# Attention values as columns for the projection, their sums on 16 rows each, reciprocal of 128x224, and a new order in a slot

## The chip, the cores and the metric

One core of a Trainium2 chip. TensorE multiplies (PE in the rows, its weight loads PEld), VectorE (DVE) and ScalarE (ACT) read and write SBUF and PSUM, GpSimd (POOL) works on SBUF, SyncE (SP) issues transfers. Each engine takes its instructions in the written order and waits on semaphores. The metric is the device time of one execution in microseconds (us).

## The reference, cut to what matters

A decoder layer on `x` (8 images of 112 tokens, 256 channels), in float32: self attention with 16 heads of 16 channels, cross attention to 375 rows of context, and a feed-forward part with rounded weights.

```
q, k, v = split(layernorm(x) @ w_qkv + b_qkv)        # 16 heads of 16
attn = softmax(where(mask, q @ k^T * 16**-0.5, -inf))
x = x + (attn @ v) @ w_out + b_out                   # heads side by side again
x = x + cross_attention(layernorm(x), ctx, mask, Wq, Wk, Wv)
x = x + gelu(layernorm(x) @ W1t + b1) @ W2t + b2
```

## The kernel before

A first stage makes queries, keys and values of all images. Then come eight slots, `a_slot(b)`, b = 0 to 7, written out for each engine; the slot of image b holds parts of three images. On TensorE: the scores S0 to S3 of image b (`scores`, for the row maxima; 4 heads each), the transposed scores T0 to T3 of image b-1 (`scores_t`), which ScalarE turns into probabilities `pt_s` (`probs`), the products with the values of image b-1 in two halves (`values`), and the rest of image b-2. Behind slot 7 a written list mixes images 6 and 7 with the first images of the cross attention; then follow cross-attention slots and the feed-forward part.

The weighted values of an image take this way. `values` (L1192 on) has 17 weight columns per head, 16 channels and a column of ones that gives the softmax sum, and writes four heads at PSUM partitions 0, 32, 64, 96 of bank `OV`; products at different quarters overlap on TensorE. ScalarE copies the bank (`values_out`, L548). `values_to_rows` (4 transposes) brings tokens to the partitions, bank `OP`. VectorE's `divide` (L853) takes the reciprocal of 16 sums per token and multiplies 112x256. `heads_to_columns` (2 transposes) turns it back, bank `SMALL`. ScalarE (`heads_out`) and VectorE (`heads_low`) make a high and a low part from it, and `project` multiplies them by `w_out`; `residual` adds the result to `x` and takes statistics.

What orders the work: a score bank is free for the next group when VectorE's `row_max` has read it, so S2 waits for the maximum of S0, S3 for that of S1, and the next slot's S0 and S1 for those of S2 and S3. T2 and T3 wait for the probabilities of T0 and T1. `shift_to_columns` transposes the maxima of all groups; its remainder (`shift_low`) is needed by T0 of the next slot. GpSimd rounds the feed-forward weights during the slots, after `weight_totals` has given it the thresholds, and takes the roots for the second layernorm.

The code starts and stops its quarter-wide products in `values`, and each engine's order stands in its `a_slot` and in the list behind the slots' loop.

## Time and profile before

| | us |
|---|---|
| median of 3 runs | 154.28 (154.16 to 155.15) |
| the profiled execution's own time | 153.75 |
| its span, first to last instruction | 151.9 |
| TensorE busy / VectorE / ScalarE / GpSimd | 144.1 / 102.9 / 78.0 / 74.3 |
| TensorE's granted clock, mean | 1.000 of full speed |

The time is that of a whole execution; the span leaves 1.85 us around the instructions. A timeline row merges neighbours of one kind: start, length from the first start to the last end, engine, line, operation, output<-inputs with sizes, and the count. Matmuls overlap, so the length of a row is more than the time to the next row's start; the starts tell what TensorE needs. A float32 product is two records, a bfloat16 product or a transpose one.

### The profile page before, as it was taken

Reading aid. Unit: us, or ns where it says so; the run is one execution under the profiler, and the core shown is the slowest. Engines: PE = TensorE matmul, PEld = TensorE weight load, DVE = VectorE, ACT = ScalarE, POOL = GpSimd, SP = SyncE. Lnnn points to the kernel's source line nnn. Section 1 sums busy time; section 2 is a strip of 40 time slices with the busy share of each in tenths; the row PEclk is TensorE's granted clock in tenths of the full one; section 3 lists DMA queues with packets and bytes.
Section 4 is the critical chain, followed back from the end, with each engine's and each line's share of the span. In section 5 each row is a group of like instructions: output and inputs, shape, how many; then the busy total and the mean of one; then the engine's idle time right before and its main releaser. Section 6 shows DMA issues by size and latency. Waiting matters only on the chain.

```text
span 151.9 us, 3827 instructions
## 1 busy us (share of the span) xinstructions
PE 144.1 (95%) x1427; PEld 123.7 (81%) x1427; DVE 102.9 (68%) x260; ACT 78.0 (51%) x176; POOL 74.3 (49%) x111
## 2 busy tenths in 40 slices
PE   6989989869999999999999999999999999999893
PEld 2458959758988989989877988988889988989792
DVE  0569985799857768769746675767577478649721
ACT  0687588615546455454637334443447977159200
POOL 3307462799210899997999967115510133010000
PEclk9999999999999999999999999999999999999999
DMA  4999747899996698733333100210011100030011
GB/s 112 356 307 360 262 124 180 305 231 231 223 212 146 202 259 200 262 132 132 131 130 136 59 0 0 63 35 15 15 30 30 35 2 0 4 101 35 0 69 69
DMA packets 11882, 19.73 MB, mean 130 GB/s; under 512 B 1972, under 2 KB 8820, under 8 KB 11608
## 3 DMA queue, kind: packets, MB, share of 16 engines
q1 hardware_dynamic: 11128, 18.53, 42.9%
q10 hardware_dynamic: 704, 0.90, 2.1%
q8 instruction: 11, 0.18, 0.5%
q0 software_dynamic: 32, 0.07, 0.1%
q14 instruction: 7, 0.06, 0.1%
HBM read 12.15 MB, written 0.92 MB: 86 GB/s over the span
## 4 chain that ended last, share of the span: by engine, by line
PE 71%; DVE 13%; DMA 4%; ACT 4%; issue 3%; POOL 2%; SPq 1%; ACTq 0%; DVEq 0%
PE bank L1069 12%; PE bank L1085 10%; PE bank L1161 7%; PE bank L1351 7%; PE bank L1308 7%; PE bank L1199 5%; DMA wk_s<-wk 4%; PE bank L1369 4%; PE bank L1188 4%; PE bank L1362 3%; DVE nmax L849 3%; PE bank L1177 3%; PE bank L1207 2%; POOL part_s L410 2%; PE bank L1297 2%
## 5 line engine op out<-in xcount | busy, mean ns | idle before, releaser
L557 ACT ACTIVATE pt_s<-bank 112x448 f32<-112x448 f32 x32 | 16.5, 542 | 15.8 <-PE bank L1188 15.7
L849 DVE TENSOR_REDUCE nmax<-bank 112x4 f32<-112x448 f32 x32 | 18.3, 615 | 0.4 <-PE bank L1177 0.4
L456 POOL TENSOR_TENSOR x_s<-x_s,b_s 112x256 f32<-112x256 f32 x8 | 5.8, 728 | 21.7 <-DVE x_s L927 16.2
L371 POOL TENSOR_SCALAR low_s<-w_s,thr 128x512 f32<-128x512 f32 x8 | 12.6, 1581 | 5.3 <-DMA k_st<-part_s 5.3
L689 DVE BATCH_NORM_STATS2 stats<-x_s 112x6 f32<-112x256 f32 x24 | 9.6, 422 | 6.1 <-DMA x_s<-x 5.6
L372 POOL TENSOR_SCALAR w_s<-w_s,thr 128x512 f32<-128x512 f32 x8 | 12.6, 1571 | 0.0
L410 POOL TENSOR_TENSOR part_s<-rest_s,part_s 128x448 bf16<-128x448 f32 x8 | 8.3, 1038 | 8.3 <-ACT part_s L479 8.3
L1161 PE MATMUL bank<-k_st,q_st 96*112 96x112 bf16 x128 | 11.9, 215 | 0.4 <-issue 0.4
L1308 PE MATMUL bank<-p2t_s,ctx_r 125*128 125x112 f32 x96 | 12.0, 275 | 0.0
L1161 PE MATMUL bank<-q_st,k_st 96*112 96x112 bf16 x128 | 11.9, 215 | 0.0
L1188 PE MATMUL bank<-ms_s,sel_s 128*112 128x112 bf16 x128 | 11.9, 215 | 0.0
L627 ACT ACTIVATE h_s<-bank,b_s 128x448 f32<-128x448 f32 x16 | 10.2, 637 | 2.7 <-PE bank L1351 2.6
L1069 PE MATMUL bank<-ctx_t,tt_s 128*112 128x375 f32 x32 | 11.5, 481 | 0.0
L947 DVE TENSOR_TENSOR hl_s<-h_s,hh_s 128x448 fp32r<-128x448 f32 x14 | 8.6, 622 | 4.3 <-ACT hh_s L639 4.1
L1308 PEld LDWEIGHTS bank<-p2t_s,ctx_r 125*128 125x128 f32 x96 | 11.4, 192 | 0.0
L1161 PEld LDWEIGHTS bank<-k_st,q_st 96*112 96x112 bf16 x128 | 10.2, 131 | 0.8 <-issue 0.8
L1177 PE MATMUL bank<-band_s,eyeb_s 112*112 112x188 bf16 x64 | 10.6, 247 | 0.0
L374 POOL TENSOR_TENSOR w_r<-w_s,low_s 128x512 fp32r<-128x512 f32 x8 | 10.2, 1278 | 0.7
L1161 PEld LDWEIGHTS bank<-q_st,k_st 96*112 96x112 bf16 x128 | 9.9, 131 | 0.0
L1362 PE MATMUL bank<-w_r,hh_s 128*128 128x256 f32 x56 | 9.5, 289 | 0.4 <-ACT hh_s L639 0.3
L1351 PE MATMUL bank<-xh_t,w_r 128*128 128x448 f32 x32 | 9.8, 386 | 0.0
L1199 PE MATMUL bank<-pt_s,v_s 112*17 112x112 f32 x256 | 9.2, 262 | 0.1
(138 smaller groups left out, 366.0 us busy)
## 6 DMA issues: line engine op xcount, KB each, us to landing
ctx_t<-ctx_cols SPq DMA_DIRECT2D x4, 750.0 KB, 17.8
ctx_r<-ctx_rows SPq DMA_DIRECT2D x4, 750.0 KB
w_s<-w_t SPq DMA_DIRECT2D x2, 1024.0 KB, 8.4
q_st<-part_s SPq DMA_DIRECT2D x12, 112.0 KB, 4.1
k_st<-part_s SPq DMA_DIRECT2D x12, 112.0 KB, 3.6
q_st<-part_s SPq DMA_DIRECT2D x6, 224.0 KB, 5.6
k_st<-part_s SPq DMA_DIRECT2D x6, 224.0 KB, 7.2
x_s<-x SPq DMA_DIRECT2D x2, 448.0 KB, 6.5
```

What stands on the lines that cost most here:

```text
L371: pool.tensor_scalar(low_s[:, c % 2, :], wf[:, sl], thr[:, 2, i:i + 1], None, ALU.is_lt).then_inc(low_ok, 1)
L557: act.activation(pt_s[:, g, :, :], banks[2 + g % 2][0:S, 0:GH * S].rearrange("p (h s) -> p h s", h=GH), ACT.Exp, scale=DH ** -0.5).then_in ...
L849: dve.tensor_reduce(nmax[:, b % 2, GH * g:GH * g + GH], banks[score_bank(b, g)][0:S, 0:GH * S].rearrange("p (h s) -> p h s", h=GH), AX.X, ...
L1069: mm = pe.matmul(out, lhs(k), rhs(k), start=(k == 0), stop=(k == KD - 1))
L1085: mm = pe.matmul(out, left[a](k), right[b](k), start=(i == 0 and k == 0), stop=(i == 2 and k == KD - 1))
L1161: pe.matmul(banks[bank][0:S, S * i:S * i + S], of_head(left, b, GH * g + i), of_head(right, b, GH * g + i), start=(i == 0), stop=False)
L1177: mm = pe.matmul(heads[:, :, a:a + EDGE], eyeb_s[0:S, 0:S], band_s[:, a:a + EDGE].unsqueeze(1).to_broadcast([S, GH, EDGE]), start=False, s ...
L1188: mm = pe.matmul(banks[2 + g % 2][0:S, S * i:S * i + S], sel_s[:, GH * g + i, :], ms_s[:, b % 2, :], start=False, stop=(i == GH - 1))
L1199: mm = pe.matmul(banks[OV][QUAD * i:QUAD * i + DH + 1, S * g:S * g + S], v_s[:, b, GH * g + i, :], pt_s[:, g, i, :], start=True, stop=True)
L1308: mm = pe.matmul(banks[YY][:, S * m:S * m + S], ctx_r[:, b * CC + c, P * m:P * m + P], p2t_s[:, c, :], start=(c == 0), stop=(c == CC - 1))
L1351: mm = pe.matmul(banks[HIDDEN_BANK[n]][:, 0:HT], w1_r[:, k, P * f:P * f + P], part[:, k, HT * h:HT * h + HT], start=(k == 0 and j == 0), s ...
L1362: pe.matmul(banks[OUT[j % 4]][:, 0:D], hh_s[:, f, P * j:P * j + P], w2_r[:, f, :], start=(f == 0), stop=False)
```

## The change

The values of an image now leave `values` already as the projection wants them. In `v_s` each pair of heads lies as 16 channels, 16 zeros, 16 channels. The first 32 of these columns are the weights for the even head, the last 32 those for the odd head, and the two products accumulate on the same 32 partitions; so one quarter holds two heads' channels side by side. `sum_s` (16 ones, 16 zeros, 16 ones) does the same for the softmax sums, which then stand on 16 rows for each head, at the columns behind. `divide` takes the reciprocal of 128x224 sums (2 blocks of 112 tokens on 128 partitions) and multiplies 128x224 from bank `OV` into bank `SMALL`. Gone are `values_out`, `values_to_rows`, `heads_to_columns` and the product that cleared the bank. The head order of queries and keys is permuted on the host to match. The value bias lies in the last image's part of `x1_s`, and three fills of GpSimd move ahead of its first weight work.

In the slot, `project(b-2)` moves from the end to between the halves of `values(b-1)`, and `residual(b-2)` from the start of the next slot into this one; `heads_out` stands before the last group of probabilities; `weight_totals` moves from the end of slot 2 to the start of slot 3. Behind slot 7 the list is reordered.

```diff
-        v_s = sb("v_s", [S, B, NH, DH + 1])
+        v_s = sb("v_s", [S, B, NH // 2, 3, DH])
+        sum_s = sb("sum_s", [S, 3, DH])
         nmax = sb("nmax", [S, 2, NH])
         pt_s = sb("pt_s", [S, NG, GH, S])
-        ov_s = sb("ov_s", [P, NG, S])
-        rec_s = sb("rec_s", [S, NH])
-        o_s = sb("o_s", [S, D])
...
+            den_s = sb("den_s", [P, KD * S], F32, slots)
...
+            pool.memset(sum_s[:, 0::2, :], 1.0).then_inc(vones_ok, 1)
+            pool.memset(sum_s[:, 1, :], 0.0).then_inc(vones_ok, 1)
+            pool.memset(v_s[:, :, :, 1, :], 0.0).then_inc(vones_ok, 1)
...
-            def values_out(b):
-                act.wait_ge(pv_ok, NG * b + NG)
-                after(act, op_ok, b)
-                act.copy(ov_s[:], banks[OV][:, 0:NG * S].rearrange("p (g s) -> p g s", g=NG)).then_inc(ov_ok, 1)
...
             def a_slot(b):
-                if b >= 2:
-                    values_out(b - 2)
                 if b >= 1:
-                    for g in range(NG):
+                    for g in range(NG - 1):
                         probs(b - 1, g)
                 if b >= 2:
                     heads_out(b - 2)
+                if b >= 1:
+                    probs(b - 1, NG - 1)
                 shift_out(b)
...
-                dve.tensor_tensor(v_s[:, b, :, 0:DH],
-                                  banks[V_BANK[b]][0:S, 0:D].rearrange("p (h d) -> p h d", h=NH),
-                                  bv_s[:].rearrange("p (h d) -> p h d", h=NH), ALU.add).then_inc(v_ok, 1)
+                dve.tensor_tensor(v_s[:, b, :, 0::2, :],
+                                  banks[V_BANK[b]][0:S, 0:D].rearrange("p (c t d) -> p c t d", t=2, d=DH),
+                                  bv_s.rearrange("p (c t d) -> p c t d", t=2, d=DH), ALU.add).then_inc(v_ok, 1)
...
             def divide(b):
-                dve.wait_ge(op_ok, b + 1)
-                after(dve, otp_ok, b)
-                o = banks[OP][0:S, :].rearrange("p (h d) -> p h d", d=QUAD)
-                dve.reciprocal(rec_s[:], o[:, :, DH]).then_inc(rec_ok, 1)
-                dve.wait_ge(rec_ok, b + 1)
-                dve.tensor_tensor(o_s[:].rearrange("p (h d) -> p h d", h=NH), o[:, :, 0:DH],
-                                  rec_s[:].unsqueeze(2).to_broadcast([S, NH, DH]), ALU.mult).then_inc(o_ok, 1)
+                dve.wait_ge(pv_ok, NG * b + NG)
+                after(dve, otl_ok, b)
+                dve.reciprocal(den_s[:], banks[OV][:, KD * S:2 * KD * S]).then_inc(den_ok, 1)
+                dve.wait_ge(den_ok, b + 1)
+                dve.tensor_tensor(banks[SMALL][:, 0:KD * S], banks[OV][:, 0:KD * S], den_s[:], ALU.mult).then_inc(o_ok, 1)
...
-                if b >= 3:
-                    residual(b - 3)
+                if b == 3:
+                    weight_totals()
                 row_max(b, 0)
                 if b == B - 2:
                     spread(1, 0)
                 row_max(b, 1)
+                if b >= 2:
+                    divide(b - 2)
                 if b == 1:
                     weight_sum(1, 0)
+                row_max(b, 2)
                 if b >= 2:
-                    divide(b - 2)
-                row_max(b, 2)
+                    heads_low(b - 2)
                 row_max(b, 3)
                 if b == 0:
                     add_value_bias(B - 2)
...
                 if b == 1:
                     weight_sum(1, 1)
                 if b >= 2:
-                    heads_low(b - 2)
-                if b == 2:
-                    weight_totals()
+                    residual(b - 2)
                 if b == B - 1:
                     norm_rows(0)
                 shift_low(b)
...
                 pe.wait_ge(exp_ok, NG * b + 2 * pair + 2)
                 if pair == 0:
-                    after(pe, ov_ok, b)
-                for g in (2 * pair, 2 * pair + 1):
-                    for i in range(GH):
-                        mm = pe.matmul(banks[OV][QUAD * i:QUAD * i + DH + 1, S * g:S * g + S], v_s[:, b, GH * g + i, :],
-                                       pt_s[:, g, i, :], start=True, stop=True)
+                    after(pe, o_ok, b)
+                for odd in range(2):
+                    g = 2 * pair + odd
+                    for n, left in ((pair, lambda i: v_s[:, b, GH * pair + i, odd:odd + 2, :]),
+                                    (KD + pair, lambda i: sum_s[:, odd:odd + 2, :])):
+                        for i in range(GH):
+                            mm = pe.matmul(banks[OV][QUAD * i:QUAD * i + QUAD, S * n:S * n + S],
+                                           left(i).rearrange("p c d -> p (c d)"), pt_s[:, g, i, :],
+                                           start=(odd == 0 and n == pair), stop=(odd == 1 and n > pair))
                     mm.then_inc(pv_ok, 1)
-
-            def values_to_rows(b):
-                pe.wait_ge(ov_ok, b + 1)
-                after(pe, o_ok, b)
-                for g in range(NG):
-                    mm = pe.transpose(banks[OP][0:S, P * g:P * g + P], ov_s[:, g, :], eye_s[:])
-                mm.then_inc(op_ok, 1)
-
-            def heads_to_columns(b):
-                pe.wait_ge(o_ok, b + 1)
-                if b == 0:
-                    pe.wait_ge(ms_ok, 1)
-                for k in range(KD):
-                    mm = pe.transpose(banks[SMALL][:, S * k:S * k + S], o_s[:, P * k:P * k + P], eye_s[0:S, 0:S])
-                mm.then_inc(otp_ok, 1)
 
             def shift_to_columns(b):
                 pe.wait_ge(max_ok, NG * (b + 1))
-                after(pe, o_ok, b - 1)
+                after(pe, ms_ok, b)
                 pe.transpose(shift_bank(b), nmax[:, b % 2, :], eye_s[0:S, 0:S]).then_inc(mt_ok, 1)
...
-                if b >= 2:
-                    values_to_rows(b - 2)
                 scores(b, 2)
                 if b >= 1:
                     scores_t(b - 1, 2)
                 scores(b, 3)
                 if b >= 1:
                     scores_t(b - 1, 3)
-                if b >= 2:
-                    heads_to_columns(b - 2)
-                if b >= 1:
-                    values(b - 1, 0)
                 if b == 0:
-                    clear_values_bank()
+                    pe.wait_ge(v_ok, 5)
                     pe.wait_ge(r1_ok, 8)
                     value_rows(B - 2)
                     value_rows(B - 1)
-                if b == 2:
-                    weight_sums()
+                if b >= 1:
+                    values(b - 1, 0)
+                if b >= 2:
+                    project(b - 2)
                 shift_to_columns(b)
                 if b >= 1:
                     values(b - 1, 1)
-                if b >= 2:
-                    project(b - 2)
+                if b == 2:
+                    weight_sums()
...
             scores_t(B - 1, 1)
-            values_to_rows(B - 2)
             queries(0)
-            heads_to_columns(B - 2)
             scores_t(B - 1, 2)
-            values(B - 1, 0)
+            project(B - 2)
+            scores_t(B - 1, 3)
             cross_scores(0)
             norm_to_columns(1)
-            project(B - 2)
-            scores_t(B - 1, 3)
+            values(B - 1, 0)
+            values(B - 1, 1)
             queries(1)
-            values(B - 1, 1)
             pe.wait_ge(exp_ok, NG * B)
+            norm_to_columns(2)
             probs_to_columns(0)
             cross_scores(1)
-            values_to_rows(B - 1)
-            norm_to_columns(2)
+            project(B - 1)
             weighted_context(0)
-            heads_to_columns(B - 1)
             queries(2)
             cross_project(0)
-            project(B - 1)
```

TensorE in slot 2, from the last transposed score group (`ms_s,sel_s`) on. Before, with `heads_to_columns` (`eye_s,o_s`), the halves of `values` (`pt_s,v_s`), the weight sums, the shift transpose (`eye_s,nmax`) and the start of the projection (`wout_h,ot_h`):

```order
L1188 MATMUL bank<-ms_s,sel_s 112x112 x4
L1215 MATMUL bank<-eye_s,o_s 128x112 [waits ms_ok,o_ok]
L1215 MATMUL bank<-eye_s,o_s 128x112
L1199 MATMUL bank<-pt_s,v_s 17x112 [waits ov_ok,exp_ok]
L1199 MATMUL bank<-pt_s,v_s 17x112 x7
L1236 MATMUL bank<-wsum,ones_s 128x4 [waits ones_ok,ws_ok]
L1221 MATMUL bank<-eye_s,nmax 16x112 [waits o_ok,max_ok]
L1199 MATMUL bank<-pt_s,v_s 17x112 [waits exp_ok]
L1199 MATMUL bank<-pt_s,v_s 17x112 x7
L1085 MATMUL bank<-wout_h,ot_h 112x256 [waits wol_ok,thr_sum,ot_ok]
L1085 MATMUL bank<-wout_h,ot_h 112x256
```

And now:

```order
L1174 MATMUL bank<-ms_s,sel_s 112x112 x4
L1188 MATMUL bank<-pt_s,v_s 32x112 [waits o_ok,exp_ok]
L1188 MATMUL bank<-pt_s,v_s 32x112 x3
L1188 MATMUL bank<-pt_s,sum_s 32x112 x4
L1188 MATMUL bank<-pt_s,v_s 32x112 x4
L1188 MATMUL bank<-pt_s,sum_s 32x112 x4
L1076 MATMUL bank<-wout_h,ot_h 112x256 [waits wol_ok,ot_ok]
L1076 MATMUL bank<-wout_h,ot_h 112x256
L1076 MATMUL bank<-wout_l,ot_h 112x256 x2
L1076 MATMUL bank<-wout_h,ot_l 112x256 [waits otl_ok]
L1076 MATMUL bank<-wout_h,ot_l 112x256
L1196 MATMUL bank<-eye_s,nmax 16x112 [waits ms_ok,max_ok]
```

The two transposes are gone, each half has 16 products with 32 columns, the first half waits for `o_ok` (VectorE's multiply) in place of `ov_ok` (ScalarE's copy), and the projection stands ahead of the shift transpose.

VectorE, slot 3, from its first row maximum (`nmax`) on. Before, with the division (`rec_s`, `o_s`), the remainder (`ot_l`), the shift's remainder (`ms_s`) and the residual (`x_s<-bank,x_s`):

```order
L849 TENSOR_REDUCE nmax<-bank 112x4 [waits mt_ok,s_ok]
L849 TENSOR_REDUCE nmax<-bank 112x4 [waits s_ok]
L857 RECIPROCAL rec_s<-bank 112x16 [waits otp_ok,op_ok]
L859 TENSOR_TENSOR o_s<-bank,rec_s 112x256 [waits rec_ok]
L849 TENSOR_REDUCE nmax<-bank 112x4 [waits s_ok] x2
L829 TENSOR_TENSOR ot_l<-bank,ot_h 128x224 [waits ot_ok,ao_ok]
L842 TENSOR_TENSOR ms_s<-bank,ms_s 16x112 [waits st_p,hi_ok]
L873 TENSOR_TENSOR x_s<-bank,x_s 112x256 [waits xb_ok,ao_ok]
L689 BN_STATS stats<-x_s 112x6 [waits x1_ok]
```

And now (the division is `den_s` and `bank<-bank,den_s`):

```order
L843 TENSOR_REDUCE nmax<-bank 112x4 [waits mt_ok,s_ok]
L843 TENSOR_REDUCE nmax<-bank 112x4 [waits s_ok]
L850 RECIPROCAL den_s<-bank 128x224 [waits otl_ok,pv_ok]
L852 TENSOR_TENSOR bank<-bank,den_s 128x224 [waits den_ok]
L843 TENSOR_REDUCE nmax<-bank 112x4 [waits s_ok]
L823 TENSOR_TENSOR ot_l<-bank,ot_h 128x224 [waits ot_ok,ao_ok]
L843 TENSOR_REDUCE nmax<-bank 112x4 [waits s_ok]
L865 TENSOR_TENSOR x_s<-bank,x_s 112x256 [waits xb_ok,ao_ok]
L683 BN_STATS stats<-x_s 112x6 [waits x1_ok]
L836 TENSOR_TENSOR ms_s<-bank,ms_s 16x112 [waits st_p,hi_ok]
```

The division keeps its place behind the second maximum but has 224 elements in both operations and waits for `pv_ok`, the products themselves; the remainder moves ahead of the fourth maximum, and the residual from behind the shift's remainder to ahead of it.

## Rows read from the trace of the kernel before

**Rows 1.** The page, part 1: busy us (share of the span) and instructions.

```profile
PE 144.1 (95%) x1427; PEld 123.7 (81%) x1427; DVE 102.9 (68%) x260; ACT 78.0 (51%) x176; POOL 74.3 (49%) x111
```

**Rows 2.** Stretch of the cross attention: length, busy us (instructions) of PE, PEld, DVE, ACT, POOL.

```profile
90.00:100.00 10.00, 10.00 (x75) 8.47 (x74) 6.76 (x20) 4.05 (x12) 4.91 (x17) 1.00 0.09 25
```

**Rows 3.** TensorE timeline, one attention slot: start us, us, line, operation, output<-inputs.

```profile
56.38 0.37 PE L1161 MATMUL bank<-k_st,q_st 96*112 96x112 bf16 x4
56.59 0.33 PE L1177 MATMUL bank<-band_s,eyeb_s 112*112 112x188 bf16 x2
...
57.96 0.60 PE L1207 MATMUL bank<-eye_s,ov_s 128*112 128x128 f32 x4
58.40 0.37 PE L1161 MATMUL bank<-k_st,q_st 96*112 96x112 bf16 x4
...
59.97 0.37 PE L1215 MATMUL bank<-eye_s,o_s 112*128 112x112 f32 x2
60.27 0.58 PE L1199 MATMUL bank<-pt_s,v_s 112*17 112x112 f32 x16
...
60.97 0.58 PE L1199 MATMUL bank<-pt_s,v_s 112*17 112x112 f32 x16
61.48 0.49 PE L1085 MATMUL bank<-wout_h,ot_h 128*112 128x256 f32 x2
...
62.28 0.37 PE L1161 MATMUL bank<-k_st,q_st 96*112 96x112 bf16 x4
```

**Rows 4.** VectorE timeline of that slot and the next, one row of ScalarE.

```profile
56.58 0.42 DVE L873 TENSOR_TENSOR x_s<-bank,x_s 112x256 f32<-112x256 f32 x1 [0.74 <-PE bank L1085]
...
57.39 1.14 DVE L849 TENSOR_REDUCE nmax<-bank 112x4 f32<-112x448 f32 x2
58.60 0.26 DVE L857 RECIPROCAL rec_s<-bank 112x16 f32<-112x16 f32 x1
58.89 0.42 DVE L859 TENSOR_TENSOR o_s<-bank,rec_s 112x256 f32<-112x256 f32 x1
59.23 1.15 DVE L849 TENSOR_REDUCE nmax<-bank 112x4 f32<-112x448 f32 x2
61.05 0.39 DVE L829 TENSOR_TENSOR ot_l<-bank,ot_h 128x224 fp32r<-128x224 f32 x1 [0.67 <-ACT ot_h L564]
...
63.80 0.37 DVE L695 BATCH_NORM_AGGREGATE mv<-stats 112x2 f32<-112x6 f32 x4
...
60.61 0.34 ACT L564 CAST ot_h<-bank 128x224 fp32r<-128x224 f32 x1
```

**Rows 5.** Quarter-wide products: timeline of loads, then groups by form (mean ns).

```profile
60.27 0.33 PEld L1199 LDWEIGHTS bank<-pt_s,v_s 112*17 112x17 f32 x16
...
L1308 PEld LDWEIGHTS bank<-p2t_s,ctx_r 125*128 125x128 f32 x96 | 11.4, 192 | 0.0
...
L1199 PE MATMUL bank<-pt_s,v_s 112*17 112x112 f32 x256 | 9.2, 262 | 0.1
...
L1199 PEld LDWEIGHTS bank<-pt_s,v_s 112*17 112x17 f32 x256 | 5.2, 97 | 2.0 <-ACT pt_s L557 0.3
```

**Rows 6.** Reciprocals of each line: count, duration ns min/median/max.

```profile
L857 DVE RECIPROCAL rec_s<-bank x8: 244/258/259, 40.7 to 84.8; 112x16 f32<-112x16 f32 x8
...
L921 DVE RECIPROCAL rec_s<-red_s x8: 146/164/165, 81.5 to 116.6; 112x1 f32<-112x1 f32 x8
...
L778 DVE RECIPROCAL root<-root x2: 160/169/178, 7.8 to 14.7; 112x4 f32<-112x4 f32 x2
```

**Rows 7.** TensorE timeline: first product behind slot 7, first behind the transition.

```profile
74.08 0.36 PE L1275 MATMUL bank<-eye_s,xr_s 112*128 112x112 f32 x2
...
88.68 0.48 PE L1297 MATMUL bank<-eye_s,p_s 112*125 112x112 f32 x3
```

**Rows 8.** GpSimd timeline at the start, idle time and releaser in brackets.

```profile
6.23 1.41 POOL L405 TENSOR_TENSOR wl_s<-wqkv_s,wh_s 128x256 fp32r<-128x256 f32 x2 [4.20 <-ACT wh_s L483]
...
12.67 0.33 POOL L414 MEMSET v_s<- 112x128 f32 x1
```

48 lines of the change are left out of this document (21 added, 27 removed).

## The prediction

> **What bounds the kernel now.** I read the page's first part, then TensorE's timeline over one attention slot, VectorE's and ScalarE's over the same stretch, then the groups by form. TensorE is busy 95% of the span, and 10.00 of 10.00 us in a stretch of the cross attention [rows 1, 2]: time that it loses in the attention slots does not come back later. One slot (number 5 of 0 to 7) runs from 56.38 to 62.28 us, 5.90 us, without a gap [rows 3]. Its parts: S0, S1, T0, T1 (scores and transposed scores of head groups 0 and 1) 1.58 us to 57.96; `values_to_rows` 0.44 to 58.40; the other four 1.57 to 59.97; `heads_to_columns` with the switch to quarter-wide products 0.30 to 60.27; the first `values` half and the shift transpose 0.70 to 60.97; the second half 0.51 to 61.48, so the shift is 0.19; the projection 0.80. VectorE in that slot waits for others: residual and statistics take 0.81 us to the next start, two reductions 1.21, the division 0.63, two more reductions as much as the first two, a remainder 0.39: 4.25 us of work and one small operation more [rows 4]. It has over 1 us to spare, and no product waits for it.
>
> **The change, part by part, on TensorE.** Removed per image are `values_to_rows`, 0.44 us, and `heads_to_columns`, 0.20 us of the 0.30: I leave 0.10 for the switch, as the neighbours stay of another shape. Added are 8 products per half: four groups of four now, each with 32 weight columns, where there were two with 17. Each product is two records, so 16 records become 32. A half's 16 records stretch over 0.58 us, the last lasting 0.26, so they start 0.021 us apart [rows 3, 5]. That gives 0.51 + 16 x 0.021 = 0.85 us for a half, the lower price. The upper: a weight load takes 97 ns with 17 columns and 192 with 128 [rows 5], 0.86 ns per column, so a load of 32 takes 13 ns more. If loads set the pace, at (0.33 - 0.10)/15 = 0.0155 us now (0.33 is how long 16 of them stretch, the last lasting 0.10), they come every 0.0285, and a half takes 31 x 0.0285 + 0.19 = 1.07, cut to 1.05. I take 0.95, in the middle: rows of neither kind have 32 columns. A half then costs 0.44 more, and a slot's TensorE work is 5.90 - 0.64 + 0.88 = 6.14 us. So the products that replace the transposes already cost more than these did.
>
> Here the Trainium skill, page "TensorE: Matmul & The Clock Gate", section "LDWEIGHTS (loading the stationary operand)", says that a load takes its number of columns over 1.2 in ns: 27 ns for 32 columns and 14 for 17. By that, 32 serial loads are an estimated 0.85 us and the half 1.04, which is the upper price again; the rows' 0.86 ns per column agree with its 0.83.
>
> **On VectorE.** The reciprocal goes from 16 elements per partition to 224. All rows of this kind: 1 element 164 ns (median), 4 elements 169, 16 elements 258 [rows 6]. An ordinary operation of this engine on 128x224 takes 0.39 us (`ot_l`, [rows 4]), about 1 ns per element beyond its start, by which 16 elements would cost 12 ns more than 4; the rows show 89 more, 7.4 ns per element. From 16 on: 258 + 208 x s. With s = 7.4 it is 1.80 us; from the longest of one and the shortest of the other (259 and 160) s = 8.25 and 1.97; from 1 to 16 elements s = 6.3 and 1.56; and if only strided reading made the 16 dear, 0.39. I take 1.75, near the slope between the two largest rows, and keep 0.39 and 1.97 for the range. The multiply of 128x224 I take at 0.39, like `ot_l`; that it writes PSUM no row shows, and it may be some hundredths more.
>
> The Trainium skill, page "VectorE: DVE Perf Modes", section "Walkthrough: the 8-slice pipeline in each mode", has the reciprocal as an iterated divide with a repeat count of 8. At one step per cycle of its 0.96 GHz that is an estimated 1.87 us for 224 elements plus the start; the rows' 7.4 ns per element agree with its 8.3 nearly, and it speaks against this change.
>
> **Where that lies.** The division stands between reductions 1 and 2 of the slot, and TensorE's first `values` half now waits for it (`o_ok`), since the bank is read by the division itself and no longer emptied by ScalarE's copy. One slot from its start: S0 ends at 0.54 (56.59 + 0.33 - 56.38); 0.05 later VectorE starts; two reductions to the next start 1.21 [rows 4]; the reciprocal starts at 1.80 and ends at 3.55; a gap of 0.03 as now; the multiply ends at 3.97; TensorE starts at 4.03. It was there at 1.58 + 1.57 + 0.10 = 3.25, so it waits 0.78. Then: half 0.95 to 4.98, projection 0.80 to 5.78, shift 0.19 to 5.97, half 0.95 to 6.92. Behind the multiply VectorE has reduction 2, the remainder (whose ScalarE copy of 0.34 [rows 4] fits beside it) and reduction 3, done by 5.55, before the shift needs them. So a slot takes 6.92 us, 1.02 more, in a ring that starts and ends at S0. The wait appears once the reciprocal costs over 3.25 - (1.80 + 0.03 + 0.39 + 0.06) = 0.97 us.
>
> **The sum.** Slot 1 has no division: 2 x 0.44 = +0.88. Slots 2 to 7: 6 x 1.02 = +6.1. In slot 6 the four aggregates, 0.3 us between two reductions [rows 4], were covered and now lie in the ring: +0.3. Slot 7 ended at 74.08 and the transition into the cross attention at 88.68 [rows 7], 14.6 us. There two images' transposes go (-1.28) and image 7's halves grow (+0.88). Its two divisions stand in VectorE's row ahead of what TensorE needs. Counted from the end of slot 7: VectorE, through with residual, normalised rows and shift remainder, starts the division of image 6 at about 0.55 and ends it at 2.7; TensorE waited 0.3 for the normalised rows, has done two score groups, the queries and a third group by 2.6, and starts `project(6)` at 3.1; the last third of that needs the remainder, which has the mask ahead of it, and comes 0.4 late. Further on `norm_to_columns(3)` waits about 0.6, and `project(7)` about 1.2, as `cross_max(1)` stands between its multiply and its remainder. Together 3.0 of waits, less some 0.7 that TensorE waits in this stretch now (14.6 less its products at the rates of rows 3, an estimate): +1.9. Together +9.2. The profiled execution took 153.75 us, so 163.0; the median of before is 0.5 above that, so I stay at **163.0** for either.
>
> At nothing I cost: ScalarE's copy of the values (it lay beside the projection, and no product waits for ScalarE in the slot); GpSimd's three fills ahead of the weights, 1,072 elements. At the 2.5 ns per element of the strided fill of 128 (0.33 us) they are 2.7 us, inside the 4.20 us for which GpSimd waits there [rows 8]; beyond that each us would delay the first weight remainders. Also the one clearing product that goes, the value bias now read from the last image's row, and `weight_sums` with its wait for the first residual, which comes over 0.5 us earlier. The thresholds come at most 3 us later to GpSimd (0.88 + 1.02 and a slot's turn), whose rounding of the weights is wanted by TensorE only behind the cross attention.
>
> **Rivals.**
> 1. The forecast, a slow reciprocal in the ring: with 1.56 and 0.85 a slot is 6.53 and the sum about +6.3 (160.0); with 1.97 and 1.05 it is 7.34 and about +12 (165.8). Chance 0.82.
> 2. The reciprocal costs what other operations do. For it: the two small rows differ by 5 ns only. Against: 16 elements. No wait in the ring, the slot is TensorE's 6.14 us: 0.88 + 6 x 0.24 - 1.28 + 0.88 + about 1 for the later order = +2.9, 156.6 (155.3 to 158.2 over the prices of a half). Chance 0.11.
> 3. Not slower: cheap reciprocal and quarter-wide products that come as fast as the loads do now, 0.0155 us. A half is then 0.51 + 16 x 0.0155 = 0.76, a slot 5.76, and the sum about 0.50 - 0.84 - 0.78 + 1 = -0.1: 153.6. It decides only below 0.83 us per half and below 0.97 us of reciprocal, both together; the pitch of 0.021 speaks against it. Chance 0.05.
> 4. Worse than the forecast's upper end, if writing PSUM from VectorE were slow too: over 166.8. Chance 0.02.
>
> **Numbers.** The range 157.5 to 166.8 takes the forecast's 160 to 165.8 and reaches to rival 2; the forecast alone is 160 to 166. About 1% (1.5 us) is what can be told from no change. Slower by over 1% (above 155.8): forecast, most of rival 2, rival 4: 0.92. Within: rival 3's larger part and the lowest of rival 2: 0.05. Faster: 0.03.
>
> **What would show it.** The reciprocal's row: 1.6 to 2.0 us, eight of them. TensorE's slots of about 6.9 us with one gap of 0.8 ahead of the first half, released by VectorE's multiply; halves of 0.85 to 1.05 with 32 records. The cross attention from image 2 on as dense as now. I am wrong if the reciprocal is under 1 us, if the gap is elsewhere, or if the slot is long without a gap.

## The result, and the profile after

The changed kernel takes 162.09 us (median of 4 runs, 161.85 to 162.69) beside 154.34 for the kernel before on the same chip: ratio 1.0497, 95% interval 1.0449 to 1.0545. The forecast was 163.0, slower. The profiled execution took 162.24 us with a span of 160.4, 8.5 more than before. In some executions of the kernels with a long stop of TensorE (see the experiments) its granted clock falls behind that stop, and the ratios leave these executions out, but for f2, where it falls in every one, and for one execution each of e1 and e2.

The page of the changed kernel, parts 1 and 4 ([rows 1] has the first line of before):

```profile
PE 146.9 (92%) x1634; PEld 125.7 (78%) x1634; DVE 113.0 (70%) x260; ACT 74.1 (46%) x168; POOL 75.2 (47%) x113
...
PE 67%; DVE 21%; issue 5%; ACT 4%; POOL 2%; DVEq 0%; POOLq 0%
```

TensorE is busy 2.8 us more (146.9 for 144.1) and yet only 92% of the span, where it was 95%: the larger part of the 8.5 us is time in which it waits. VectorE has 10.1 us more work. "issue 5%" is time on the chain for which the profile shows no wait; before it was 3%.

TensorE in slot 5, the same slot as in [rows 3]; columns are start, us, engine, line, operation, output<-inputs, count, and in brackets idle time and releaser:

```profile
60.45 0.41 PE L1147 MATMUL bank<-k_st,q_st 96*112 96x112 bf16 x4
...
63.48 0.37 PE L1174 MATMUL bank<-ms_s,sel_s 128*112 128x112 bf16 x4
64.27 0.40 PE L1188 MATMUL bank<-pt_s,v_s 112*32 112x112 f32 x8 [0.41 <-DVE bank L852]
64.46 0.40 PE L1188 MATMUL bank<-pt_s,sum_s 112*32 112x112 f32 x8
...
65.17 0.49 PE L1076 MATMUL bank<-wout_h,ot_h 128*112 128x256 f32 x2
...
65.96 0.26 PE L1196 MATMUL bank<-eye_s,nmax 112*16 112x112 f32 x1
66.16 0.40 PE L1188 MATMUL bank<-pt_s,v_s 112*32 112x112 f32 x8
...
67.06 0.41 PE L1147 MATMUL bank<-k_st,q_st 96*112 96x112 bf16 x4
```

The slot runs from 60.45 to 67.06, 6.61 us (5.90 before). Ahead of the first half of `values` TensorE is idle for 0.41 us until VectorE's multiply (L852) is done. The half itself goes from 64.27 to 65.17, 0.90 us; its 8-record rows start 0.19 apart, 0.024 us per record. VectorE in the same slot (to be read beside [rows 4]):

```profile
61.07 1.16 DVE L843 TENSOR_REDUCE nmax<-bank 112x4 f32<-112x448 f32 x2 [0.33 <-PE bank L1163]
62.14 1.55 DVE L850 RECIPROCAL den_s<-bank 128x224 f32<-128x224 f32 x1
63.72 0.40 DVE L852 TENSOR_TENSOR bank<-bank,den_s 128x224 f32<-128x224 f32 x1
...
64.60 0.39 DVE L823 TENSOR_TENSOR ot_l<-bank,ot_h 128x224 fp32r<-128x224 f32 x1
```

The reciprocal takes 1.55 us where it took 0.26, and the multiply begins 0.03 us behind it. Over all eight images (count, duration in ns, minimum/median/maximum), and the loads of the sums' products by form:

```profile
L850 DVE RECIPROCAL den_s<-bank x8: 1540/1547/1557, 41.0 to 89.3; 128x224 f32<-128x224 f32 x8
```

```profile
L1188 PEld LDWEIGHTS bank<-pt_s,sum_s 112*32 112x32 f32 x256 | 7.4, 110 | 0.0
```

Two rows have nothing that answers to them before. In slots 3 and 4 TensorE stops for 0.97 and 0.67 us ahead of a product of the third transposed group, and the profile names no releaser but "issue":

```profile
49.70 0.26 PE L1174 MATMUL bank<-ms_s,sel_s 128*112 128x112 bf16 x1 [0.97 <-issue]
...
56.62 0.31 PE L1174 MATMUL bank<-ms_s,sel_s 128*112 128x112 bf16 x3 [0.67 <-issue]
```

Where the 8.5 us lie, from the starts of the slots' first products in the two traces (us from one slot's start to the next):

| slot | 1 | 2 | 3 | 4 | 5 | 6 | 7 | behind slot 7, to the first `p_s` product of image 1 |
|---|---|---|---|---|---|---|---|---|
| before | 4.69 | 6.17 | 5.90 | 5.89 | 5.90 | 5.90 | 5.90 | 14.60 |
| after | 5.34 | 6.85 | 7.30 | 6.97 | 6.61 | 6.88 | 7.77 | 15.71 |

That is 7.4 us in the slots and 1.1 behind them; what comes ahead (+0.26) and behind (-0.24) cancels. The 7.77 of slot 7 holds a wait of 1.08 us for the normalised rows (`xr_s`), with which the transition begins:

```profile
81.71 0.38 PE L1247 MATMUL bank<-eye_s,xr_s 112*128 112x112 f32 x2 [1.08 <-DVE xr_s L723]
```

A part of it has a cause of its own, to be seen in VectorE's and GpSimd's rows of that moment:

```profile
80.47 1.10 DVE L723 TENSOR_SCALAR xr_s<-x_s,mv,root 112x256 f32<-112x256 f32 x1
...
83.79 0.34 DVE L830 TENSOR_SCALAR mask_i<-mask_i 112x375 f32<-112x375 int32 x1
...
84.67 1.44 DVE L723 TENSOR_SCALAR xr_s<-x_s,mv,root 112x256 f32<-112x256 f32 x1
```

```profile
80.15 1.26 POOL L373 TENSOR_TENSOR w_r<-w_s,low_s 128x512 fp32r<-128x512 f32 x1
...
82.98 1.62 POOL L371 TENSOR_SCALAR w_s<-w_s,thr 128x512 f32<-128x512 f32 x1
84.68 1.28 POOL L373 TENSOR_TENSOR w_r<-w_s,low_s 128x512 fp32r<-128x512 f32 x1
```

`xr_s` takes 1.10 and 1.44 us where its median over the eight images is 0.41. Both times it runs beside GpSimd's TENSOR_TENSOR of 128x512 and ends 0.15 us behind it, 81.57 for 81.41 and 86.11 for 85.96. `mask_i`, an operation of the same kind, takes 0.34 beside GpSimd's TENSOR_SCALAR. Before, `mask_i` was the one beside the TENSOR_TENSOR:

```profile
75.08 1.04 DVE L836 TENSOR_SCALAR mask_i<-mask_i 112x375 f32<-112x375 int32 x1
```

```profile
74.63 1.28 POOL L374 TENSOR_TENSOR w_r<-w_s,low_s 128x512 fp32r<-128x512 f32 x1
```

`mask_i` took 1.04 us there and ended 0.21 us behind it. The first `xr_s` of that kernel, beside a TENSOR_SCALAR, took 0.66 (from 73.16).

### The profile page after: what moved, and what is told of

The parts are those of the page before. It is cut to its first block, busy times and chain, and to the rows that moved or that the text cites. A ratio compares the mean times of both kernels' runs of the same rounds, so it can differ in the third digit from the quotient of the medians.

```text
span 160.4 us, 4222 instructions
## 1 busy us (share of the span) xinstructions
PE 146.9 (92%) x1634; PEld 125.7 (78%) x1634; DVE 113.0 (70%) x260; ACT 74.1 (46%) x168; POOL 75.2 (47%) x113
## 4 chain that ended last, share of the span: by engine, by line
PE 67%; DVE 21%; issue 5%; ACT 4%; POOL 2%; DVEq 0%; POOLq 0%
PE bank L1060 11%; PE bank L1076 11%; PE bank L1188 9%; PE bank L1280 7%; PE bank L1111 5%; PE bank L1147 5%; PE bank L1341 4%; PE bank L1323 4%; DVE nmax L843 4%; DVE den_s L850 4%; PE bank L1334 3%; DVE hl_s L939 3%; PE bank L1174 2%; PE bank L1163 2%; PE bank L1269 2%
## 5 line engine op out<-in xcount | busy, mean ns | idle before, releaser
L843 DVE TENSOR_REDUCE nmax<-bank 112x4 f32<-112x448 f32 x32 | 18.9, 615 | 2.5 <-PE bank L1163 2.5
L1188 PE MATMUL bank<-pt_s,v_s 112*32 112x112 f32 x256 | 12.4, 265 | 1.9 <-DVE bank L852 1.9
L850 DVE RECIPROCAL den_s<-bank 128x224 f32<-128x224 f32 x8 | 12.4, 1548 | 0.0
L1188 PE MATMUL bank<-pt_s,sum_s 112*32 112x112 f32 x256 | 12.1, 259 | 0.0
L623 ACT ACTIVATE h_s<-bank,b_s 128x448 f32<-128x448 f32 x16 | 10.1, 636 | 2.6 <-PE bank L1323 2.6
L1174 PEld LDWEIGHTS bank<-ms_s,sel_s 128*112 128x112 bf16 x128 | 9.3, 131 | 1.9 <-issue 1.9
L1147 PEld LDWEIGHTS bank<-k_st,q_st 96*112 96x112 bf16 x128 | 9.5, 131 | 1.4 <-issue 0.9
```

What stands on the lines that cost most here:

```text
L843: dve.tensor_reduce(nmax[:, b % 2, GH * g:GH * g + GH], banks[score_bank(b, g)][0:S, 0:GH * S].rearrange("p (h s) -> p h s", h=GH), AX.X, ...
L850: dve.reciprocal(den_s[:], banks[OV][:, KD * S:2 * KD * S]).then_inc(den_ok, 1)
L1147: pe.matmul(banks[bank][0:S, S * i:S * i + S], of_head(left, b, GH * g + i), of_head(right, b, GH * g + i), start=(i == 0), stop=False)
L1174: mm = pe.matmul(banks[2 + g % 2][0:S, S * i:S * i + S], sel_s[:, GH * g + i, :], ms_s[:, b % 2, :], start=False, stop=(i == GH - 1))
L1188: mm = pe.matmul(banks[OV][QUAD * i:QUAD * i + QUAD, S * n:S * n + S], left(i).rearrange("p c d -> p (c d)"), pt_s[:, g, i, :], start=(odd ...
```

## The experiments

Twelve kernels. Ratios are against the kernel before on the same chip, with their 95% interval; slot lengths are read from TensorE's timeline as above. The table has them together; e1, e2, e4 and h3 leave out or change a part of the computation, as said with each.

| kernel | ratio | slots 1 to 6, us |
|---|---|---|
| changed kernel | 1.0497 (1.0449 to 1.0545) | 5.34 6.85 7.30 6.97 6.61 6.88 |
| e1: copy for the reciprocal | 1.0351 (1.0272 to 1.0429) | 5.34 6.37 8.18 6.13 6.72 6.13 |
| e2: reciprocal of half the columns | 1.0327 (1.0218 to 1.0436) | 5.34 6.39 9.84 6.14 6.14 6.17 |
| e3: before, with a reciprocal of 224 | 1.0479 (1.0417 to 1.0540) | 4.80 6.92 6.85 6.86 6.85 6.94 |
| e4: without the products for the sums | 1.0107 (1.0051 to 1.0162) | 4.73 6.19 5.82 5.93 5.93 6.19 |
| f1: context loads later | 1.0498 (1.0461 to 1.0535) | 5.33 6.87 9.64 6.62 6.62 6.87 |
| f2: reciprocal twice | 1.1579 (1.1531 to 1.1628) | 5.33 9.81 8.71 9.70 9.72 9.97 |
| f4: two banks, shift last | 1.0345 (1.0313 to 1.0376) | 5.11 6.33 9.42 6.21 6.96 6.46 |
| f5: 16 weight columns | one run, 163.7 us | 5.34 6.86 9.38 6.62 6.62 6.88 |
| h1: 48 products more at the start | 1.0538 (1.0478 to 1.0597) | 5.33 6.87 6.59 7.82 6.61 6.88 |
| h2: 104 products more at the start | 1.0546 (1.0448 to 1.0643) | 5.34 6.98 6.61 8.47 6.62 6.87 |
| h3: second weights' load later | 1.0448 (1.0391 to 1.0506) | 5.34 6.86 6.59 6.63 6.61 6.88 |
| h4: f4 and 104 products more | 1.0298 (1.0229 to 1.0367) | 5.11 6.32 6.12 6.20 6.50 6.46 |

A "stop without a semaphore" is a stop of TensorE like those of slots 3 and 4 above, for which the profile names no releaser but "issue". The slots of e2, f1, f4 and f5 come from profiled executions in which TensorE's clock fell behind such a stop (the 9.4 to 9.8 of slot 3), as shown below.

### Is the wait the reciprocal's? (e1, e2, e3, f2)

e1, against the changed kernel:

```diff
-                dve.reciprocal(den_s[:], banks[OV][:, KD * S:2 * KD * S]).then_inc(den_ok, 1)
+                dve.tensor_copy(den_s[:], banks[OV][:, KD * S:2 * KD * S]).then_inc(den_ok, 1)
```

> VectorE copies the 128x224 sums instead of taking their reciprocal (0.4 us for 1.55); the division's result is left out. Ring theory (a slot is as long as S0, two reductions, reciprocal, multiply, half, projection, shift, half): the wait ahead of the first half goes in every slot, a slot falls from 6.61 to the 6.04 us of TensorE's own work, the list behind slot 7 loses its 1 us waits, and the whole comes to 156 to 157.5 us. Rival (the added products alone are the loss, the reciprocal lies beside them): 161.5 to 162.5, as the changed kernel.

e2, reciprocal of the first 112 columns, used for both blocks:

```diff
-                dve.reciprocal(den_s[:], banks[OV][:, KD * S:2 * KD * S]).then_inc(den_ok, 1)
+                dve.reciprocal(den_s[:, 0:S], banks[OV][:, KD * S:KD * S + S]).then_inc(den_ok, 1)
...
-                dve.tensor_tensor(banks[SMALL][:, 0:KD * S], banks[OV][:, 0:KD * S], den_s[:], ALU.mult).then_inc(o_ok, 1)
+                dve.tensor_tensor(wide_s(SMALL), wide_s(OV), den_s[:, 0:S].unsqueeze(1).to_broadcast([P, KD, S]), ALU.mult).then_inc(o_ok, 1)
```

> Reciprocal of 112 of the 224 columns, used for both blocks of tokens (the second block's own sums are left out). From 258 ns at 16 and 1,547 at 224 elements, 6.2 ns each, it takes 0.85 us, under the 0.97 at which the ring starts to wait. Ring theory: no wait ahead of the first half, a slot of 6.04 us and a whole within 0.5 us of the kernel with the copy. Rival (every ns of the reciprocal costs a ns, no threshold): 0.45 us per slot and division more than the copy, so over 3 us above it.

Measured: 1.0351 and 1.0327, medians 160.0 and 160.5 us; the executions with the clock at full speed throughout took 158.89 and 159.41 (e1) and 158.24 (e2, one only). The copy takes 381 ns (median), the half reciprocal 848:

```profile
L853 DVE RECIPROCAL den_s<-bank x8: 840/848/857, 40.8 to 87.6; 128x112 f32<-128x112 f32 x8
```

In neither does TensorE wait ahead of the first half, and slots 4 and 6 of e1 and 4 to 6 of e2 take 6.13 to 6.17 us. So at 0.85 us the reciprocal is hidden and at 1.55 it costs 6.61 - 6.13 = 0.48 us per slot: the waiting starts at about 1.55 - 0.48 = 1.07 us of reciprocal, where 0.97 was worked out, and some 6.14 is TensorE's own work in a slot, 0.1 more than the 6.04 expected here. But e1's total lay between what the two theories expected. Its stop without a semaphore had grown from 0.97 to 1.86 us, and a second stood in slot 5:

```profile
49.71 0.26 PE L1174 MATMUL bank<-ms_s,sel_s 128*112 128x112 bf16 x1 [1.86 <-issue]
...
62.45 0.36 PE L1174 MATMUL bank<-ms_s,sel_s 128*112 128x112 bf16 x3 [0.38 <-issue]
```

A part of what the ring gave back was lost to something that is no part of the ring: slots 3 and 5 are 2.05 and 0.59 us over 6.13, and without that the profiled execution would have taken 156.8 us, inside what was expected. Behind slot 7 the expectation held only in part. The wait for the normalised rows falls from 1.08 to 0.38 us, where `xr_s` takes 0.40 again (beside a TENSOR_SCALAR):

```profile
79.05 0.38 PE L1247 MATMUL bank<-eye_s,xr_s 112*128 112x112 f32 x2 [0.38 <-DVE xr_s L723]
```

The 1.05 us ahead of the last third of `project(7)` stay at 1.04 in e1 and in e2: they belong to the new order, in which the remainder `ot_l` stands behind `cross_max(1)`, and not to the reciprocal. From the start of slot 1 to the first `p_s` product of image 1 the changed kernel takes 63.43 us and e1 60.90 (54.95 before); less the stops (1.05 and 2.64) that is 62.38 and 58.26. By this estimate the reciprocal and what hangs on it cost 4.1 us (0.7 of it the stretched `xr_s`), the products and the new order 3.3, and the stops 1.05.

e3, the kernel before with a reciprocal of 14 columns per head, 224 in all, the rest unchanged (and the first slot's buffers arranged for it):

```diff
-                dve.reciprocal(rec_s[:], o[:, :, DH]).then_inc(rec_ok, 1)
+                dve.reciprocal(rec_s[:], o[:, :, DH - 13:DH + 1]).then_inc(rec_ok, 1)
```

> The kernel before, in which the reciprocal takes 14 columns per head (224 elements) in place of the one that it needs; nothing else changes. Ring theory: it has 0.7 us of cover in a slot there (from its start at 58.60 to heads_to_columns at 59.97 less the multiply), so 1.3 us more of it make TensorE wait about 0.7 for the multiply and again up to 0.3 for the last maximum ahead of the shift transpose: 6.6 to 6.9 us per slot, 159 to 161 us in all. Rival (only the added products cost): 154 to 155, as before.

Measured: 161.7 us, 1.0479. VectorE's row and TensorE's, in slot 5:

```profile
61.76 1.56 DVE L860 RECIPROCAL rec_s<-bank 112x224 f32<-112x224 f32 x1
```

```profile
63.84 0.41 PE L1218 MATMUL bank<-eye_s,o_s 112*128 112x112 f32 x2 [0.54 <-DVE o_s L862]
```

The slots take 6.85 us, as expected: by the starts `heads_to_columns` comes 0.71 us later (0.54 of it idle) and the shift transpose, which waits for VectorE's later reductions, another 0.21. The large reciprocal alone costs the kernel before as much as the whole change. The total passed the upper end of what was expected, 161, because two more divisions stand behind slot 7: that stretch grew by 2.1 us (waits of 1.23 and 0.58 for the same multiply).

f2, each reciprocal twice:

```diff
                 dve.reciprocal(den_s[:], banks[OV][:, KD * S:2 * KD * S]).then_inc(den_ok, 1)
-                dve.wait_ge(den_ok, b + 1)
+                dve.wait_ge(den_ok, 2 * b + 1)
+                dve.reciprocal(den_s[:], banks[OV][:, KD * S:2 * KD * S]).then_inc(den_ok, 1)
+                dve.wait_ge(den_ok, 2 * b + 2)
```

> The changed kernel with each reciprocal of 128x224 done twice, one behind the other. If the reciprocal is in the ring of every slot, each slot from 2 to 7 grows by 1.55 + 0.03 us; in slots 3 and 4, whose stops without a semaphore now take the place of the wait, by 1.0 and 1.3 only; 8.7 us there, and 1 to 3 us more behind slot 7, where two divisions stand: 171.8 to 174. If VectorE had time to spare in the slots, less than half of that: under 167.

Measured: 178.65 us, 1.1579, over the 174 that was the most expected. The wait is what was worked out: 0.41 + 1.58 = 1.99 us, and TensorE's row has 2.00. The rest is the clock. The stretches of slot 5 (length; busy us of PE, PEld, DVE, ACT, POOL; granted clock, DMA share, GB/s):

```profile
72.65 0.40 PE L1190 MATMUL bank<-pt_s,v_s 112*32 112x112 f32 x8 [2.00 <-DVE bank L854]
```

```profile
70.00:72.00 2.00, 0.65 (x12) 0.52 (x9) 1.97 (x2) 0.44 (x1) 0.00 (x0) 1.00 0.31 124
72.00:74.00 2.00, 1.35 (x33) 1.05 (x33) 1.88 (x5) 0.79 (x2) 0.00 (x0) 0.78 0.32 132
74.00:76.00 2.00, 2.00 (x15) 1.60 (x19) 0.41 (x1) 0.23 (x1) 0.00 (x0) 0.50 0.33 135
76.00:78.00 2.00, 2.00 (x49) 1.83 (x42) 1.13 (x4) 0.02 (x1) 0.00 (x0) 0.87 0.30 126
```

After the wait of 2.00 us TensorE runs at 0.50 of full speed (1.2 for 2.4 GHz, the lower of its two levels) for some 3 us. Slot 5 is 9.72 us, 3.11 more than in the changed kernel, of which the second reciprocal is 1.58 and the clock the other 1.5. The longer reciprocal confirms the ring, and shows that a wait can cost more than its length.

### What do the products themselves cost? (e4, f5)

e4 takes the products for the sums away and the reciprocal of the values instead, so the division is by something else:

```diff
-                    for n, left in ((pair, lambda i: v_s[:, b, GH * pair + i, odd:odd + 2, :]),
-                                    (KD + pair, lambda i: sum_s[:, odd:odd + 2, :])):
+                    for n, left in ((pair, lambda i: v_s[:, b, GH * pair + i, odd:odd + 2, :]),):
...
-                dve.reciprocal(den_s[:], banks[OV][:, KD * S:2 * KD * S]).then_inc(den_ok, 1)
+                dve.reciprocal(den_s[:], banks[OV][:, 0:KD * S]).then_inc(den_ok, 1)
```

> The changed kernel without the eight products per half that make the sums; the reciprocal is taken of the values themselves, so the softmax sums are left out. Each half falls from 0.90 to about 0.52 us. Ring theory: both halves lie in the ring, so a slot falls by 2 x 0.38 to 5.85 us and the whole by 8 x 0.76 = 6.1 to about 156; the wait ahead of the first half stays at 0.4 or more. Rival (the wait alone sets the slot's length and the halves lie beside it): 160 or more.

Measured: 155.9 us, 1.0107, 6 us less than the changed kernel. The reciprocal is as long as there, and TensorE still waits 0.41 to 0.50 us ahead of the first half (0.76 in slot 6); but a half takes 0.52 us for 0.90, and 6.61 - 2 x 0.38 = 5.85. Slots 4 and 5 take 5.93, where the wait is 0.50. So both halves lie in the ring. That the total met the 156 expected is in part luck: a slot gives back 0.68 us and not 0.76, and no stop without a semaphore is left, which is worth another 1.05.

f5 gives the even heads' products 16 weight columns in place of 32 (the odd heads' come first):

```diff
-                for odd in range(2):
+                for odd in (1, 0):
...
-                            mm = pe.matmul(banks[OV][QUAD * i:QUAD * i + QUAD, S * n:S * n + S],
-                                           left(i).rearrange("p c d -> p (c d)"), pt_s[:, g, i, :],
-                                           start=(odd == 0 and n == pair), stop=(odd == 1 and n > pair))
+                            mm = pe.matmul(banks[OV][QUAD * i:QUAD * i + DH * (1 + odd), S * n:S * n + S],
+                                           left(i)[:, 0:1 + odd].rearrange("p c d -> p (c d)"), pt_s[:, g, i, :],
+                                           start=(odd == 1 and n == pair), stop=(odd == 0 and n > pair))
```

> The changed kernel, where the products of the even heads have 16 weight columns in place of 32 (they come second and add to the first 16 rows; the odd heads' come first with 32 columns). If loads set the pace of the quarter-wide products, a half gets shorter by 16 records x 0.5 x 16 columns x 0.86 ns, 0.1 us, to 0.80 us, and the loads of 16 columns take about 97 ns for 110. If the products themselves set it, a half stays at 0.90 us. Time within 1 us of 162 either way.

```profile
58.97 0.40 PE L1188 MATMUL bank<-pt_s,v_s 112*32 112x112 f32 x8 [0.41 <-DVE bank L852]
...
59.35 0.40 PE L1188 MATMUL bank<-pt_s,v_s 112*16 112x112 f32 x8
...
59.87 0.37 PE L1076 MATMUL bank<-wout_h,ot_h 128*112 128x256 f32 x1
```

```profile
L1188 PEld LDWEIGHTS bank<-pt_s,sum_s 112*32 112x32 f32 x128 | 3.9, 114 | 0.0
...
L1188 PEld LDWEIGHTS bank<-pt_s,sum_s 112*16 112x16 f32 x128 | 3.7, 100 | 0.0
```

The loads take 100 ns in place of 114, and the half still lasts from 58.97 to 59.87, 0.90 us: halving the width of half the loads leaves the half as it was, so the width does not set the pace of these products (0.80 was expected if it did). The one execution took 163.7 us, more than expected, with a stop of 1.55 us without a semaphore and the clock at 0.50 behind it.

### What are the stops without a semaphore? (f1, h1, h2, h3)

Theory at first: the context's loads, which start at 48.9 us, delay TensorE's instructions. f1 holds them back:

```diff
             sp.wait_ge(vp_ok, B)
+            sp.wait_ge(max_ok, NG * 6)
             for c in range(4):
```

> The changed kernel, with the eight loads of the context held back until the last row maximum of slot 5, so they start near 67 us in place of 49 us. Theory that TensorE's stops without a semaphore (0.97 us at 49.70, 0.67 us at 56.62) come from these transfers: both go, slots 3 and 4 take 6.6 us as slot 5 does, together 1.0 us less; the time is 161.0, or about 161.5 if a smaller stop appears behind 67 us. Rival, that they belong to the place in the program: both stay, 162.1.

```profile
50.50 0.26 PE L1175 MATMUL bank<-ms_s,sel_s 128*112 128x112 bf16 x1 [1.81 <-issue]
```

```profile
49.00:51.00 2.00, 0.50 (x8) 0.50 (x9) 1.28 (x3) 0.21 (x1) 1.62 (x2) 1.00 0.00 0
51.00:53.00 2.00, 2.00 (x43) 1.61 (x42) 0.92 (x2) 1.11 (x3) 1.92 (x2) 0.74 0.04 8
53.00:55.00 2.00, 2.00 (x19) 1.60 (x22) 0.59 (x2) 0.24 (x1) 2.00 (x2) 0.50 0.01 4
```

The first stop did not go, it is 1.81 us now, while the DMA engines move nothing (0 GB/s in that stretch). The second did go. So for the first stop this theory fell. The profiled execution took 164.39 us with the clock at 0.50 behind the stop; two of the six stayed at full clock, at 161.25 and 162.12.

What all these stops have in common is their count. Counting TensorE's products from the start of the execution to the moment of a stop (the count is behind PE's busy time):

```profile
0.00:48.72 48.72, 44.12 (x460) 35.29 (x460) 35.48 (x81) 25.73 (x53) 23.69 (x37) 1.00 0.91 238
```

```profile
0.00:47.85 47.85, 43.15 (x460) 34.83 (x460) 34.42 (x83) 25.69 (x53) 23.73 (x37) 1.00 0.92 242
0.00:62.07 62.07, 55.51 (x712) 45.74 (x712) 43.15 (x103) 30.78 (x65) 35.71 (x46) 1.00 0.88 229
```

The next product is 461 in the changed kernel, e1, e2, f1, f4 and f5, and 713, 252 further, for the later ones of e1 and f4; the second stop of the changed kernel stands ahead of product 586 by the records, 125 further.
```profile
q8 instruction: 13, 0.21, 0.6%
```

13 packets of together 0.21 MB are 16 KB each, or 64 bytes for each of 256 instructions, and 1634 products with 1634 loads are 12.8 times 256; before it were 11 packets for 2854. Read in stretches of a quarter of a us, the trace of the changed kernel has the packet ahead of the first stop at 47.0 to 47.25 us, and TensorE goes on at 49.70; in f1 it is at 47.75 to 48.0 and 50.50, in e1 at 47.0 to 47.25 and 49.71. New theory: TensorE has used up a block of its instructions and waits for the next, with which it goes on some 2.6 us after the packet; and the packet waits behind the transfers that fill the DMA engines until 47 us.

The Trainium skill, page "Runtime: NRT & Kernel Launch", section "Instruction fetch mechanics", says that an engine's instructions are a first-in first-out store refilled in 16 KiB blocks of 256, by a DMA queue of the engine's own, and calls the cost of crossing a block mostly hidden. The trace agrees on the block; of the 13 packets of a kernel one or two stood ahead of a stop, and there the crossing cost up to 2.02 us (e2), so it was not hidden.

h1 and h2 move the edges of the blocks without touching anything behind the start: the 24 warm-up products of 448 columns become 72 of 149, or 128 of 84.

```diff
-WARM = 24
+WARM = 72
...
-                    pe.matmul(banks[bank][:, 0:HT], warm_s[:, 0:P], warm_s, start=True, stop=True)
+                    pe.matmul(banks[bank][:, 0:149], warm_s[:, 0:P], warm_s[:, 0:149], start=True, stop=True)
```

> The changed kernel with 48 more products ahead of everything: the 24 warm-up products of 448 columns are 72 of 149, the same columns in all. In five kernels so far TensorE's stop stands ahead of its 461st product (counting from the start), and further ones 126 to 127 or 252 to 253 products on; the queue named instruction moved 13 packets of 16 KB. Theory, TensorE waits for the next block of its instructions, 128 products with their loads: the stop moves 48 products towards the start of the kernel, to the ones that were the 413th, at about 45.8 us, and is not at the third score group of slot 3 any more. Its length is open between 0.8 and 3 us, since these blocks are asked for 48 products earlier too; 162 to 165 us. Rival, something else at that place of the program: the stop stays at the third transposed group of slot 3.

> The changed kernel with 104 more products ahead of everything: 128 warm-up products of 84 columns with 32 weight columns in place of 24 of 448. With blocks of 128 products the edges of the blocks then stand 24 products later in the program than now. Theory: the block that arrives at 49.7 us is wanted 24 products later, which TensorE reaches at 48.7 + 1.2 = 49.9, so the stop of 0.97 us goes or is under 0.3, and the one of 0.67 moves or goes: 160.6 to 161.4 us. Rival, that more instructions alone are what costs: 163 and more.

```profile
60.23 0.28 PE L1188 MATMUL bank<-pt_s,v_s 112*32 112x112 f32 x1 [0.93 <-issue]
```

```profile
0.00:60.00 60.00, 53.89 (x712) 48.14 (x712) 44.64 (x98) 29.92 (x63) 34.28 (x45) 1.00 0.88 233
```

```profile
58.47 0.28 PE L1188 MATMUL bank<-pt_s,v_s 112*32 112x112 f32 x1 [1.57 <-issue]
```

```profile
0.00:58.20 58.20, 51.37 (x713) 45.61 (x713) 43.53 (x95) 29.65 (x62) 32.73 (x44) 1.00 0.89 237
```

Measured: 162.45 and 163.12 us, 1.0538 and 1.0546. In both the stop at the third transposed group of slot 3 is gone, and slot 3 takes 6.59 and 6.61 us. What stop there is stands in the second half of `values` in slot 4 (0.93 us) and in the first half of slot 4 (1.57 us): other places of the program, but again ahead of product 713 or 714 of the execution. That the stops belong to the count and not to the place is shown by this. Two things came out otherwise than expected: h1 has no stop at its product 461 at all (its packet moved at 41.75 us already), and in h2 the later stop is 1.57 us where the changed kernel had 0.67, so that the time came out 1.7 us above the upper end of what was expected and met the number of the rival (163, more instructions alone). The trace speaks against that rival: slot 1 starts as early as in the changed kernel (33.76 for 33.99), and slots 3 and 5 take 6.61 and 6.62. Those later blocks move while the context's loads fill the DMA engines, and f1, where these loads are held back, has no stop at that count.

h3 takes 1 MB out of the transfers ahead of the first stop:

```diff
-                if unit == 0:
-                    ffn_weights(1)
...
             sp.wait_ge(vp_ok, B)
+            sp.wait_ge(max_ok, NG * 5)
+            ffn_weights(1)
             for c in range(4):
...
-                dve.wait_ge(ld_w[i], 16)
+                dve.wait_ge(ld_w[0], 16)
                 n = KD * F // 2
-                w = (w1_s, w2_s)[i]
+                w = w1_s
```

> The changed kernel with the load of the second feed-forward weights (1 MB), which stands at 24.8 us ahead of half of the query and key copies, and the context's loads, held back until slot 4 is through; the second threshold is made from the first weights' sums, so that no sum waits for that load (this leaves out that sum and makes the second rounding another). Theory, TensorE's instructions wait behind these transfers: the transfers end near 43 us in place of 48, the block of instructions that now moves at 47.0 moves at 43 to 44.5, no stop at 49.7 and none at 56.6, slots 3 and 4 of 6.6 us, 161.1. Rival, that the block comes a fixed time after TensorE asks for it, whatever the transfers: the stop is 1.8 us, as with the context loads alone held back, and 164.

```profile
48.45 0.26 PE L1175 MATMUL bank<-ms_s,sel_s 128*112 128x112 bf16 x1 [0.22 <-issue]
```

```profile
45.00:46.00 1.00, 1.00 (x32) 0.83 (x21) 0.83 (x3) 0.00 (x0) 0.00 (x0) 1.00 0.73 141
46.00:47.00 1.00, 1.00 (x21) 1.00 (x19) 0.74 (x3) 0.00 (x0) 0.65 (x3) 1.00 0.06 22
```

Measured: 161.02 us, 1.0448. The transfers end at 46 us (22 GB/s from 46 to 47, where the changed kernel has 213), the packet moves at 45.75, TensorE goes on at 48.45, 2.7 us later, and the stop is 0.22 us. The second is gone, and slots 3 to 5 take 6.59, 6.63 and 6.61 us. The same block, wanted at the same product, moves at 45.75 here and at 46.0 to 48.5 in the kernels with these transfers in the way, so this pair alone is not much beyond the scatter. The transfers ended 3 us later than I had estimated, which is why 0.22 was left.

The time from one edge to the next packet says more. If the edges lie 128 products apart, the one ahead of product 461 is product 333. TensorE passes it at 41.8 us in the changed kernel, and the packet follows 5.2 us later; in h3 it is 4.4 us (41.3 to 45.75), in the kernel before 3.9 (42.6 to 46.5). The next packet comes 4.0 us behind its edge (49.7 to 53.75) in the changed kernel, with the context's loads under way, and 1.0 us (50.5 to 51.5) in f1, where they are held back. In h1, whose edge comes earlier (39.1 us), it is 2.6 us to 41.75, which is why that kernel has no stop at product 461. And from 63 to 70 us, with the DMA engines busy for 0.57 and then 0.33 of their time, the changed kernel's packets move within 0.5 us of the edge. So the block follows the transfers. It also says when a stop comes: when this delay and the 2.7 us behind the packet are more than 128 products take. Up to product 461 these take 7.5 us in the kernel before (3.9 + 2.7 = 6.6, no stop) and 6.9 in the changed one (5.2 + 2.7 = 7.9, stop 0.97).

### Can the ring be opened? (f4, h4)

f4 lets the values of even and odd images use different banks, so that the first half no longer waits for the multiply of the image before, and puts the shift behind the second half:

```diff
+        def ov_bank(b):
+
+            return (OV, SMALL)[b % 2]
...
-                dve.tensor_tensor(banks[SMALL][:, 0:KD * S], banks[OV][:, 0:KD * S], den_s[:], ALU.mult).then_inc(o_ok, 1)
+                dve.tensor_tensor(den_s[:], banks[ov_bank(b)][:, 0:KD * S], den_s[:], ALU.mult).then_inc(o_ok, 1)
...
-                    after(pe, o_ok, b)
+                    after(pe, o_ok, b - 1)
...
-                shift_to_columns(b)
                 if b >= 1:
                     values(b - 1, 1)
+                shift_to_columns(b)
```

> The changed kernel with the values of even images in bank 4 and of odd ones in bank 6, the multiply writing SBUF, and the shift transpose behind the second half instead of ahead of it. The first half then waits for the multiply of one image earlier, so the wait of 0.41 us ahead of it goes. Theory: slots of 6.15 to 6.3 us, bound by TensorE's products, 159.5 to 160.5 in all. Rival: VectorE's work in a slot (four reductions, reciprocal, multiply, remainder, residual with statistics, shift remainder: 5.8 us and the gaps) bounds it, and the wait only moves to the projection or to the shift: slots of 6.5 us, 161.5 to 162.

h4 is f4 with the 104 products of h2:

> The kernel with two banks and the shift last (159.5 us, stops of 1.65 and 0.72 without a semaphore), with the same 104 products more at the start. Theory: its first stop shrinks by 24 products' time, 1.1 us, to 0.5, and no clock falls: 158.0 to 158.7. Rival: no change, 159.5. Either way what is left over the kernel before is TensorE's own added work and the stretch behind slot 7.

Measured: 159.48 us (1.0345) and 158.58 (1.0298), f4 at the lower edge of what the theory expected and h4 inside it, with slots of 6.12 and 6.20 us in h4 and neither wait nor stop in slots 1 to 4. The ring is open; which of f4's three changes (two banks, the multiply writing SBUF, the shift last) does how much was not separated. It is the best order found for these products, and still 3% slower than the kernel before; no version with them that beats it was found. Slot 5 takes 6.50: the remainder `ot_l`, which now has both inputs in SBUF, takes 0.69 us there beside a TENSOR_SCALAR of GpSimd (and 0.73 in slot 7), while in slots 2, 3, 4 and 6 of the same kernel it takes 0.39, in slot 3 beside a TENSOR_SCALAR too; why is open:

```profile
61.69 0.69 DVE L861 TENSOR_TENSOR ot_l<-den_s,ot_h 128x224 fp32r<-128x224 f32 x1
```

## Why the prediction was right, and where its terms were off

**The mechanism and its place: as forecast, shown.** TensorE waits ahead of the first half, released by VectorE's multiply, in slots 2 and 5 to 7 of the changed kernel, and in slots 3 and 4 too where no stop takes the wait's place (h1). e1 and e2 take the wait away, f2 makes it 1.58 us longer, and e3 brings it into the kernel before. Rival 2, the cheap reciprocal, and rival 3 fell with the 1547 ns.

**The reciprocal: mis-sized.** 1.75 was taken, 1.55 measured, a little below the 1.6 to 2.0 that the prediction named as its sign. From 16 to 224 elements it is (1547 - 258) / 208 = 6.2 ns per element, and 112 elements (848) lie on the same line. The 7.4 between 4 and 16 elements overstated it, by 0.2 us in the end; the slope from 1 to 16 elements, 6.3, kept as the lower end, was the one that held. By the repeat count of 8 of the Trainium skill, page "VectorE: DVE Perf Modes", section "Walkthrough: the 8-slice pipeline in each mode", the estimate was 1.87 us at 8.3 ns per element; the trace has 6.2, and the measurement decides.

**A half of the values: mis-sized a little.** 0.95 taken, 0.90 measured. Both theories of its pace were off: records start 0.024 us apart, not 0.021, and halving the width of half the loads changes nothing (f5), so the upper price rested on a wrong cause (the loads of 32 columns did take 110 ns, as it said). The lower price, 0.85, was nearer.

**The ring.** With 1.55 for 1.75 and 0.90 for 0.95 twice, the prediction's sum for a slot, 6.92, becomes 6.62; slot 5 takes 6.61. That this fits to 0.01 is in part luck. The two reductions take 1.07 us to the reciprocal's start and not 1.21: the 1.21 was read in the kernel before, where the reciprocal waits for the transposes of `values_to_rows` too (57.96 + 0.60, and it starts at 58.60). And from the end of the multiply to TensorE's start it is 0.15 us and not 0.06. In the same way TensorE's work of 6.14 is what e1 and e2 show, but the halves are 0.05 shorter each and the score groups 0.08 longer together: TensorE is ready for the first half at 3.33 us and not at 3.25. So the gap was 0.49 us by the starts, forecast 0.78. The six slots cost 6 x 0.71 and 0.27 for the aggregates, 4.5 us of own ring, where 6.4 was forecast.

**Slot 1 and the transition.** Slot 1 took 0.65 more, 0.88 forecast. The transition, with the wait of 1.08 at its head, cost 2.19 for 1.9. Its parts differ: the wait for the normalised rows was 1.08 and not 0.3, as `xr_s` stretched beside GpSimd (0.38 in e1 and e2, where it does not); `project(6)` lost at most 0.2 and not the 0.9 that its two terms make; further on a wait was 0.53, forecast 0.6 (it is for ScalarE's `tt_s` and stands in e1 too); `project(7)` lost 1.05 ahead of its last third, forecast 1.2, behind `cross_max(1)`.

**A step that was missing.** The prediction costed TensorE's added instructions only by their time on the engine. They also have to be brought: with 207 more products and as many loads the 128 products of a block go by sooner, and in slots 3 and 4 the kernel lost 0.69 and 0.36 us to it (7.30 and 6.97 for 6.61), 1.05 in all. h1 and h2 show that the count decides, f1 and h3 that the transfers hold the blocks up.

The sum, forecast against measured: slot 1 0.88 / 0.65; own ring of slots 2 to 7 6.4 / 4.6 (the 6.72 by which those slots grew, less 1.05 and 1.08); transition 1.9 / 2.19; stops 0 / 1.05; together 9.2 / 8.5. The total is nearer than its parts, and that is luck: the stops, which the prediction did not have, made good for more than half of the 1.8 us by which it had the ring too dear. Without them the total would have been 7.4 more, some 161 us, still inside its range (h3, where 0.22 of them is left, took 161.02).

**At nothing costed.** Slot 1 starts 0.26 us later than before (33.99 for 33.73); in e1, e2, f1, f5 and h3, which have the same fills and value bias, it starts between 33.48 and 33.94. So GpSimd's fills and the value bias cost next to nothing. Behind the transition the changed kernel is 0.24 us quicker.

What stays open: why a half's records start 0.024 us apart here and 0.021 with 17 columns; which transfer exactly a block of instructions waits behind, since the trace shows when its packet moves and not when it was asked for; and how the 3.3 us of products and new order divide, since no run has the new order with the old products.

## What to carry to other kernels

An iterated operation such as the reciprocal has a price per element of its own: before making an operand larger to save a transpose, take its slope from two sizes far apart, and see whether it stands in the ring that frees the next image's bank. Replacing few wide products by many narrow ones costs instructions as well as time on the engine; where the DMA engines are full, count the products up to there and look at the queue of kind "instruction". And a wait of TensorE that is worked out to 1.5 or 2 us may cost more than its length: behind each of the 2.00 us waits of f2 the clock fell.

## What the runs showed of the hardware

- **Blocks of instructions.** TensorE's instructions came in packets of 16 KB, one per 128 products with their loads. Ahead of product 461, 586 or 713 of the execution it stopped for 0.22 to 2.02 us, and it went on 2.5 to 3.0 us after the block's packet, wherever that stood in the program. The packet moved within about 1 us of the edge before it where the DMA engines were at rest (f1) or busy for 0.33 to 0.57 of their time (changed kernel from 63 us), and 2.6 to 5.2 us behind it where they were full (h1, before, h3, changed kernel).
- **The clock.** Behind an idle stretch of 1.55 us (f5), 1.65 (f4), 1.81 (f1), 2.02 (e2) and 2.00 (f2) the granted clock was 0.50 for about 3 us (once in f2 for over 6); behind 1.57 (h2) and 1.86 (e1) in the profiled executions and behind the waits up to 1.29 us (f2) it stayed at 1.00. Such an execution takes some 2 us more, with nothing changed in the kernel.
- **VectorE beside GpSimd.** A TENSOR_SCALAR of VectorE from SBUF to SBUF that started during GpSimd's TENSOR_TENSOR of 128x512 took until 0.15 us behind its end: 1.10 and 1.44 us for 0.41 (`xr_s`), 1.04 for 0.34 (`mask_i`, 0.21 behind). VectorE's statistics of `x_s` (BATCH_NORM_STATS2), also from SBUF to SBUF, kept their 0.43 us when they started during one (53.04 and 66.62 in the changed kernel). Beside GpSimd's TENSOR_SCALAR of the same size the rows are mixed: `mask_i` of the changed kernel kept its 0.34 and one `xr_s` of the kernel before its 0.40 (at 76.67), while three others there took 0.57, 0.66 and 0.84. The Trainium skill, page "SBUF — State Buffer", section "SBUF: two separate sides", has certain operations of VectorE and those of GpSimd lock one pair of ports, which the first to start holds for its whole instruction while the other waits. The rows beside the TENSOR_TENSOR agree; `xr_s` of 0.66 us, which ended 0.7 us ahead of the TENSOR_SCALAR beside it, does not, and the measurement decides. In the changed kernel this put 0.7 us on the path at 81.71.
- **Writing PSUM.** VectorE's multiply of 128x224 from PSUM into PSUM took 0.40 us, the subtraction of the same size with its output in SBUF 0.39: rival 4 had nothing to stand on.
